# Graph attention: the second step's spread and added rows issued ahead of the wait for the exponential

## Chip, cores and metric

One core of one Trainium2 chip. The time is that of the whole program in device microseconds, the median of the runs. The profile is one execution with the hardware profiler on.

## What is computed

Four graph layers over 3125 nodes of 128 features and 100,000 edges, sorted by their target. The change is in the second layer, a GATv2 with four heads of 32, run three times. For each edge (`src`, `dst`):

```python
x_i, x_j = xl[dst], xr[src]
e = jax.nn.leaky_relu(x_i + x_j, NEG_SLOPE)
logit = jnp.einsum('ehc,hc->eh', e, att)
m = jax.ops.segment_max(logit, dst, num_segments=n)
ex = jnp.exp(logit - m[dst])
den = jax.ops.segment_sum(ex, dst, num_segments=n)
out = jax.ops.segment_sum(alpha[..., None] * x_j, dst, num_segments=n)
```

with `alpha = ex / (den[dst] + 1e-16)`. In the kernel the row that is gathered for an edge's source is weighted and summed; the row of its target is spread from the window of nodes that the edge points into.

## The kernel before

`attention` runs once for each of the three layers. A window is 125 nodes (25 of them). 125 edges are a tile, four tiles a quad (200 quads, the edges in order of their target). A step (a "team") is one quad against one window that it touches: 224 steps, in 14 blocks of 16 steps; a block's steps go in 4 groups of 4. The kernel works on two blocks at once: while the logits of step k are made, the rows of step c = k - 16 are weighted and summed.

What each engine does in a step:

- **POOL** (`gather_quads`) gathers the source rows of a quad, one indirect DMA for each tile, into a ring of 20 quads. **SP** (`pass_quads`) lets it go on when a quad's last step has been weighted, and tells TensorE (`here`) when a quad has landed.
- **TensorE**, `spread_rows` (L846): 12 matmuls (L854) take the target rows from three bf16 parts of the window's rows with a one-hot matrix `hot_t` into `zp`, one half of which belongs to even steps, one to odd; then two matmuls (L857, four records in the trace) add the gathered rows through an identity. `spread_rows(k + 1, ...)` is issued in step k, so it is one step ahead.
- **VectorE** makes the logits from `zp` (L999, L1003, L1006) and weights the rows of step c (L1014), adds finished sums (L1022), and makes one-hot matrices for picks (L968).
- **ScalarE** widens the one-hot of step c (L741), copies the weights' tail (L742) and issues the loads of one-hots.
- **TensorE**, `sum_rows` (L861): four matmuls (L868, eight records) sum the weighted rows of step c; `pick` (L871, L876) makes the rows of every fourth quad's last tile by a one-hot matmul over all 25 windows, in three cuts of 9, 8 and 8, instead of a gather.

Between two blocks stands the softmax of the block that has all its logits. It is a chain: TensorE transposes the logits (L886), VectorE scans them (L1032, L1033), TensorE turns the ends (L893), VectorE carries them over (L1041 to L1047), TensorE turns the carries (L897), VectorE subtracts the maximum (L1054 to L1060), ScalarE takes the exponential (L763, inside its `weigh`), TensorE transposes weights and maxima back (L906) and multiplies a small row (L907), which releases VectorE's copy into `tail` (L1064) and ScalarE's `fade` (L767). Then the next block starts: ScalarE lays out picked sources (L751), VectorE makes the first logits and the first weighted rows (L1014), and TensorE the first sum (L868).

In 12 of a layer's 14 softmaxes TensorE has one pick to fit in, `late_pick`: its first cut before the ends are turned, its second and third (32 records) behind the carries. The softmax of block 13 (counted from 1) has none, and that of block 14 ends the layer. Behind the pick, TensorE's sequencer reads the next four steps' places (quad, slot of the ring, window) into registers: `step_places`, 12 values in one load (L617). In the kernel before, the wait for the exponential and the transposes follow, and the moved call stands in `four_steps`, behind the softmax:

```python
places = step_places(nc, pe, g, BSTEPS * b + BSTEPS + 1) if more else None
hold(pe, exped, b + 1, held_up_too)
```

`hold` is a wait for a semaphore that the sequencer makes by itself before it goes on. The engines issue their instructions in the order of the program; nothing reorders them. The first step of a block has its rows spread before the softmax, so it is the second step's (16b + 1 of the layer) that are issued after it.

Of the kernel before, what the change touches and what calls it, by code (L numbers as in the profile page):

```python
# [31 lines left out]
BSTEPS = TEAMS // BLOCKS  # L32
BT = BSTEPS * HALF
SIDE_BLOCKS = BLOCKS // 2
GROUP = BSTEPS // 4
# [6 lines left out]
AHEAD = 4  # L42
# [380 lines left out]
def landed(i, dmas=1):  # L423

    return 16 * dmas * (i + 1)
# [189 lines left out]
def step_places(nc, eng, g, k, n=AHEAD):  # L615

    _, got = nc.values_load_multi_w_load_instructions(g.place[0:1, bass.ds(3 * k, 3 * n)], engines=(eng.engine,), min_val=0, max_val=QUADS - 1,  # L617
                                                      skip_runtime_bounds_check_because="prepare counts them from the step and its window")
    slots = [nc.s_assert_within(v, 0, RING - 1, skip_runtime_bounds_check_because="prepare takes it modulo the ring") for v in got[1::3]]
    wins = [nc.s_assert_within(v, 0, WIN - 1, skip_runtime_bounds_check_because="prepare counts them up from 0, one for each later window") for v in got[2::3]]  # L620
    return list(zip(got[0::3], slots, wins))
# [28 lines left out]
def attention(nc, g, table, xl, xr, ft, att, own_att, own_logit):  # L650
# [4 lines left out]
    with Scope(nc) as sc:  # L655
# [185 lines left out]
        @block.tensor  # L841
        def _(pe):
            begin(pe, spread, closed)
            pe.sem_inc(mixed, len(CUTS))

            def spread_rows(k, m, q, source):  # L846
                p = q % 2
                quad, at, w = source
                own = [parts[:, part, bass.ds(w, 1), :].rearrange("p w f -> p (w f)") for part in range(3)]
                pe.wait_ge(hot_t_in[q], landed(m))  # L850
                pe.wait_ge(summed, after(k, 2))
                for j in range(HALF):
                    for part in range(3):
                        pe.matmul(zp[:, p, j, 0:ROW], hot_t[:, q, j * P:(j + 1) * P], own[part], start=part == 0 and j % 2 == 0, stop=False, skip_group_check=True)  # L854
                hold(pe, here, (quad & 255) + 1, held_up_too)
                for half in range(2):
                    ins = pe.matmul(zp[:, p, 2 * half:2 * half + 2, 0:ROW], g.ident[0:P, 0:P], rows[:, bass.ds(at, 1), 2 * half:2 * half + 2, :].rearrange("p a j f -> p (a j) f"),  # L857
                                    start=False, stop=True, skip_group_check=True)
                ins.then_inc(spread, 1)

            def sum_rows(c, q):  # L861
                p = q % 2
                pe.wait_ge(made, after(c))
                pe.wait_ge(tailed, after(c))
                pe.wait_ge(weighted, after(c))
                pe.wait_ge(accd, after(c, 2))
                for j in range(HALF):
                    ins = pe.matmul(sums[:, p, 0:ACCW], hot32[:, p, j * P:(j + 1) * P], values[:, p, j, :], start=j == 0, stop=j == HALF - 1)  # L868
                ins.then_inc(closed, 1)

            def pick(t, r, bank=mixture):  # L871
                pe.wait_ge(noded, len(CUTS) * t + r + 1)
                if r == 0 and not (isinstance(t, int) and t == 0):
                    pe.wait_ge(evicted, t)
                for w in range(*CUTS[r]):
                    ins = pe.matmul(bank, hot_n[:, w, :], xr[:, w, :], start=w == 0, stop=w == WIN - 1)  # L876
                ins.then_inc(mixed, 1)

            def softmax(b, more=True, picked_by=None, late_pick=None):
                if picked_by is not None:  # L880
                    hold(pe, evicted, picked_by, held_up_too)
                if late_pick is not None:
                    hold(pe, noded, len(CUTS) * (late_pick + 1), held_up_too)
                hold(pe, summed, after(BSTEPS * b + BSTEPS - 1), held_up_too)
                for h in range(HEADS):
                    ins = pe.transpose(turn[0:BT, 0, h * P:(h + 1) * P], logit[:, :, h], g.ident[0:P, 0:P])  # L886
                ins.then_inc(turned, 1)
                if late_pick is not None:
                    hold(pe, accd, after(BSTEPS * b - 1), held_up_too)
                    pick(late_pick, 0, late)  # L890
                hold(pe, ends_ready, b + 1, held_up_too)
                for k in range(2):
                    ins = pe.transpose(turn[0:HEADS, 1, k * BT:(k + 1) * BT], ends[:, k, :], g.ident[0:BT, 0:BT])  # L893
                ins.then_inc(ends_turned, 1)
                hold(pe, carry_ready, b + 1, held_up_too)
                for k in range(2):
                    ins = pe.transpose(turn[0:BT, 1, 2 * BT + k * HEADS:2 * BT + (k + 1) * HEADS], carry_t[:, k, :], g.ident[0:HEADS, 0:HEADS])  # L897
                ins.then_inc(carry_turned, 1)
                if late_pick is not None:
                    for r in range(1, len(CUTS)):  # L900
                        pick(late_pick, r, late)
                places = step_places(nc, pe, g, BSTEPS * b + BSTEPS + 1) if more else None
                hold(pe, exped, b + 1, held_up_too)
                for n, t in enumerate((weight, mx)):
                    for h in range(HEADS):
                        pe.transpose(turn[0:P, n, h * BT:(h + 1) * BT], t[:, h, :], g.ident[0:BT, 0:BT])  # L906
                pe.matmul(sums[:, 0, 256:256 + HEADS], slot[:, :], delta[:, :], start=True, stop=True).then_inc(weights_turned, 1)  # L907
                if late_pick is not None:
                    hold(pe, evicted, late_pick + 1, held_up_too)
                return places  # L910

            def four_steps(b, i, places=None, picking=True):
                for q in range(AHEAD):
                    k = BSTEPS * b + AHEAD * i + q
                    if q or not (isinstance(i, int) and i == 0):
                        sum_rows(k - BSTEPS - 1, (q - 1) % AHEAD)
                    if places is None:
                        places = step_places(nc, pe, g, k + 1)
                    if picking and q:
                        pick(PER * b + i - IDLE + FIRST, q - 1)  # L920
                    spread_rows(k + 1, GROUP * b + i + (q + 1) // AHEAD, (q + 1) % AHEAD, places[q])

            for t in range(FIRST):
                for r in range(len(CUTS)):
                    pick(t, r)
            pe.wait_ge(own_ready, 1)
            spread_rows(0, 0, 0, step_places(nc, pe, g, 0, 1)[0])

            def spreads(i, picking):
                places = step_places(nc, pe, g, AHEAD * i + 1)  # L930
                for q in range(AHEAD):
                    if picking and q:
                        pick(i - IDLE + FIRST, q - 1)
                    spread_rows(AHEAD * i + q + 1, i + (q + 1) // AHEAD, (q + 1) % AHEAD, places[q])

            spreads(0, IDLE == 0)
            with pe.Fori(1, GROUP - 1) as i:
                spreads(i, True)
            spreads(GROUP - 1, False)

            with pe.Fori(1, LAST) as b:
                four_steps(b, 0, softmax(b - 1, picked_by=PER * b + FIRST - 1, late_pick=PER * b + FIRST - 1), IDLE == 0)
                with pe.Fori(1, GROUP - 1) as i:
                    four_steps(b, i)
                four_steps(b, GROUP - 1, None, False)
                sum_rows(BSTEPS * b - 1, AHEAD - 1)
            for b in range(LAST, BLOCKS):
                if b == LAST:
                    places = softmax(b - 1, picked_by=PICKS - 1, late_pick=PICKS - 1)
                else:  # L950
                    places = softmax(b - 1, picked_by=PICKS)
                four_steps(b, 0, places, False)
                with pe.Fori(1, GROUP) as i:
                    four_steps(b, i, None, False)
                sum_rows(BSTEPS * b - 1, AHEAD - 1)
            softmax(BLOCKS - 1, more=False)
            with pe.Fori(0, GROUP) as i:
                for q in range(AHEAD):
                    sum_rows(TEAMS - BSTEPS + AHEAD * i + q, q)
# [1932 lines left out]
```

## Time and profile before

| | us |
|---|---|
| median of 3 runs | 7199.69 |
| lowest, highest | 7174.41, 7213.34 |
| the profiled execution | 7214.41 |
| its span on the core | 7212.7 |
| TensorE busy (matmuls) | 5318.9 (74%) |
| VectorE busy | 4158.0 (58%) |
| GpSimd (POOL) busy | 3650.8 (51%) |
| ScalarE busy | 1525.0 (21%) |

The three attention layers with what lies between them take the stretch from about 1085 to 5645 us of the span. "Idle before" in a row is the time that the engine did nothing ahead of that instruction, and the name behind the arrow is what ended it. Matmuls overlap: the next one starts before the one ahead has ended, so the time from one row's start to the next row's start is what a group costs TensorE in a closed sequence. PEld is TensorE's load of weights, PEldq its sequencer.

### The profile page before, as it was taken

What the parts mean: (1) busy time and instruction counts of PE and PEld (TensorE: products, weight loads), DVE (VectorE), ACT (ScalarE), POOL (GpSimd) and SP (SyncE); (2) the same over time, 40 slices, a digit from 0 to 9 for tenths busy, and PEclk for the clock granted to TensorE, in tenths of its full rate; (3) what the DMA queues carried; (4) which work ended last, traced back from release to release, by engine and by line L of the source; (5) the groups of instructions that cost most, each with busy time, mean ns of one, the idle gap of its engine ahead of it and who ended that gap; (6) DMA issues with size and microseconds to landing.
All of it is one profiled execution on the core that took longest, in us unless ns stands there. A gap on an engine that the chain in (4) does not pass through costs nothing. (4 is left out here: it accounts for less than half of the span.)

```text
span 7212.7 us, 144041 instructions
## 1 busy us (share of the span) xinstructions
PE 5318.9 (74%) x38223; PEld 4489.8 (62%) x38224; DVE 4158.0 (58%) x8933; ACT 1525.0 (21%) x3777; POOL 3650.8 (51%) x3022
## 2 busy tenths in 40 slices
PE   7878856787877657788777567877787357888886
PEld 6754435677767547677666456777676245666665
DVE  8985136555656565556555665555555754555554
ACT  4753010111111101111111101111111102333334
POOL 0000006566666545566566265666566017676662
PEclk9988968898999878899888788988987678999997
DMA  6854512233333322233233222323233113333332
GB/s 171 218 143 118 149 45 69 72 88 78 83 80 83 90 67 74 74 85 82 75 77 86 77 68 74 88 77 80 74 83 87 42 50 86 99 98 99 99 98 75
DMA packets 697472, 642.34 MB, mean 89 GB/s; under 512 B 247063, under 2 KB 637612, under 8 KB 696540
## 3 DMA queue, kind: packets, MB, share of 16 engines
q0 software_dynamic: 240480, 224.74, 13.4%
q10 hardware_dynamic: 283209, 250.20, 12.0%
q1 hardware_dynamic: 173619, 165.34, 8.6%
q8 instruction: 87, 1.43, 0.1%
q14 instruction: 77, 0.63, 0.0%
HBM read 530.33 MB, written 106.38 MB: 88 GB/s over the span
## 5 line engine op out<-in xcount | busy, mean ns | idle before, releaser
L567 POOL DMA_INDIRECT rows<-row_table,now x2250 | 2769.3, 1231 | 2384.8 <-issue 1539.2
L999 DVE SCALAR_TENSOR_TENSOR z<-zp,own 125x512 f32<-125x512 f32 x672 | 463.1, 689 | 1370.4 <-PE zp L857 557.3
L868 PE MATMUL sums<-both,hot 125*125 125x137 f32 x5376 | 894.1, 312 | 450.1 <-DVE both L1014 128.1
L868 PEld LDWEIGHTS sums<-both,hot 125*125 125x125 f32 x5376 | 806.6, 210 | 614.3 <-issue 411.1
L567 POOL DMA_INDIRECT rows<-node_table,now x700 | 848.1, 1212 | 669.2 <-issue 608.9
L854 PE MATMUL zp<-parts,hot_t 125*125 x8100 | 695.0, 236 | 341.3 <-issue 315.9
L854 PEld LDWEIGHTS zp<-parts,hot_t 125*125 125x125 bf16 x8100 | 636.5, 147 | 391.9 <-issue 388.3
L857 PE MATMUL zp<-rows,ident 125*125 x2700 | 846.4, 434 | 33.5 <-issue 29.6
L876 PE MATMUL turn<-xr,ft 125*125 125x132 f32 x5700 | 814.8, 300 | 73.9 <-DVE ft L968 67.1
L876 PEld LDWEIGHTS turn<-xr,ft 125*125 125x125 f32 x5700 | 776.9, 210 | 96.6 <-DVE ft L968 69.7
L741 ACT CAST hot<-hot 125x500 f32<-125x500 bf16 x672 | 408.6, 608 | 1964.4 <-PE sums L868 459.3
L968 DVE TENSOR_TENSOR ft<-turn,nodes 125x1000 f32<-125x1000 f32 (+1 forms) x450 | 559.4, 1244 | 98.5 <-ACT turn L751 49.6
L1313 PE MATMUL mixture<-row_parts,at 125*125 125x384 bf16 x2500 | 539.1, 363 | 82.8 <-DVE at L1370 42.4
L857 PEld LDWEIGHTS zp<-rows,ident 125*125 125x125 f32 x2700 | 495.6, 205 | 126.8 <-issue 69.4
L1014 DVE TENSOR_TENSOR both<-rows,xl 125x512 f32 (+1 forms) x672 | 461.1, 687 | 83.2 <-PE sums L868 38.7
L1313 PEld LDWEIGHTS mixture<-row_parts,at 125*125 125x125 bf16 x2500 | 360.6, 152 | 206.7 <-issue 114.2
L1003 DVE TENSOR_REDUCE both<-z 125x16 f32<-125x512 f32 x672 | 456.5, 679 | 1.6
L1370 DVE TENSOR_TENSOR at<-spread_srcs,nodes 125x1625 bf16<-125x1625 f32 x200 | 356.7, 1785 | 167.6 <-remote 150.1
L1303 PE MATMUL zp<-own_parts,hot_t 128*125 x2688 | 270.2, 232 | 161.6 <-issue 141.3
L1407 DVE TENSOR_TENSOR pb<-zp,rows 125x512 f32<-125x512 f32 x224 | 154.6, 690 | 405.6 <-DMA rows<-picked_rows 325.1
L1303 PEld LDWEIGHTS zp<-own_parts,hot_t 128*125 128x125 bf16 x2688 | 220.2, 142 | 204.1 <-issue 201.6
L876 PE MATMUL sums<-xr,ft 125*125 125x132 f32 x1800 | 293.6, 335 | 66.9 <-issue 51.2
(466 smaller groups left out, 6072.7 us busy)
## 6 DMA issues: line engine op xcount, KB each, us to landing
hot_t<-hots_t ACTq DMA_DIRECT2D x902, 122.1 KB
hot<-hots ACTq DMA_DIRECT2D x896, 122.1 KB
counts<-pairs SPq DMA_DIRECT2D x55, 685.1 KB
rows<-row_table,now POOLq DMA_INDIRECT x2250
spread_slots<-slot_table POOLq DMA_DIRECT2D x56, 488.3 KB
hots_t<-hot_t SPq DMA_DIRECT2D x112, 218.8 KB
hots<-hot_dst SPq DMA_DIRECT2D x112, 218.8 KB
pairs<-cells SPq DMA_DIRECT2D x25, 685.1 KB
```

Of the source, the lines that this page charges most:

```text
L567: pool.indirect_dma_start(rows[:, q, j, :], None, table, bass.IndirectOffsetOnAxis(ap=now[:, n, lane + j:lane + j + 1], axis=0)).then_inc( ...
L741: act.copy(hot32[:, q % 2, :], hot[:, q, :]).then_inc(made, 1)
L854: pe.matmul(zp[:, p, j, 0:ROW], hot_t[:, q, j * P:(j + 1) * P], own[part], start=part == 0 and j % 2 == 0, stop=False, skip_group_check=True)
L857: ins = pe.matmul(zp[:, p, 2 * half:2 * half + 2, 0:ROW], g.ident[0:P, 0:P], rows[:, bass.ds(at, 1), 2 * half:2 * half + 2, :].rearrange(" ...
L868: ins = pe.matmul(sums[:, p, 0:ACCW], hot32[:, p, j * P:(j + 1) * P], values[:, p, j, :], start=j == 0, stop=j == HALF - 1)
L876: ins = pe.matmul(bank, hot_n[:, w, :], xr[:, w, :], start=w == 0, stop=w == WIN - 1)
L968: dve.tensor_tensor(hot_n[:, lo:hi, :], src, each(nodes[:, lo:hi], P), ALU.is_equal).then_inc(noded, 1)
L999: dve.scalar_tensor_tensor(out=z[:, p, :, :], in0=zp[:, p, :, 0:D], scalar=0.0, in1=rows_of(own_att, HALF), op0=ALU.max, op1=ALU.mult).the ...
L1003: dve.tensor_reduce(bent[:, p, :, :], z[:, p, :, :].rearrange("p j (h c) -> p j h c", h=HEADS), AX_X, ALU.add).then_inc(reduced, 1)
L1014: dve.tensor_tensor(values[:, q % 2, :, 0:D].rearrange("p j (h c) -> p j h c", h=HEADS), rows[:, bass.ds(at, 1), :, 0:D].rearrange("p a j ...
L1303: ins = pe.matmul(zp[:, p, j, :], hot_t[:, q, j * P:(j + 1) * P], own_parts[:, part, bass.ds(w, 1), :].rearrange("p w f -> p (w f)"), star ...
L1313: ins = pe.matmul(mixture[:, p, 0:3 * D], hot_n[:, w, :], row_parts[:, w, :, :].rearrange("p k f -> p (k f)"), start=w == 0, stop=w == WIN ...
```

## The change

`softmax` takes the spread of the second step's rows into itself, behind the register load and in front of the wait for the exponential; `four_steps` leaves out that call when it is handed places by the softmax. It applies wherever the softmax is followed by another block, 13 times in a layer.

```diff
@@ -899,7 +899,10 @@
                 if late_pick is not None:
                     for r in range(1, len(CUTS)):
                         pick(late_pick, r, late)
-                places = step_places(nc, pe, g, BSTEPS * b + BSTEPS + 1) if more else None
+                places = None
+                if more:
+                    places = step_places(nc, pe, g, BSTEPS * b + BSTEPS + 1)
+                    spread_rows(BSTEPS * b + BSTEPS + 1, GROUP * b + GROUP, 1, places[0])
                 hold(pe, exped, b + 1, held_up_too)
@@ -910,6 +913,7 @@
                 return places
 
             def four_steps(b, i, places=None, picking=True):
+                ahead = places is not None
                 for q in range(AHEAD):
                     k = BSTEPS * b + AHEAD * i + q
                     if q or not (isinstance(i, int) and i == 0):
@@ -918,7 +922,8 @@
                         places = step_places(nc, pe, g, k + 1)
                     if picking and q:
                         pick(PER * b + i - IDLE + FIRST, q - 1)
-                    spread_rows(k + 1, GROUP * b + i + (q + 1) // AHEAD, (q + 1) % AHEAD, places[q])
+                    if q or not ahead:
+                        spread_rows(k + 1, GROUP * b + i + (q + 1) // AHEAD, (q + 1) % AHEAD, places[q])
```

TensorE's order in the softmax, in the loop over blocks 1 to 11, from the last cut of the late pick on. `place` is the table of places, `turn`, `sums` and `zp` are PSUM tiles, `xl` holds the weights in this stage, `xr` the rows that the pick takes. Before:

```order
L876 MATMUL sums<-xr,ft 125x132 x8
L617 ISA
L617 TENSOR_LOAD place
L906 MATMUL turn<-ident,xl 125x64 x8
L907 MATMUL sums<-delta,slot 125x4
L850 REGISTER_ALU
L851 ISA
L854 ISA
L854 MATMUL zp<-parts,hot_t 125x132
```

And in the changed kernel (its L909 and L910 are L906 and L907 of before):

```order
L876 MATMUL sums<-xr,ft 125x132 x8
L617 ISA
L617 TENSOR_LOAD place
L850 ISA
L854 ISA
L854 MATMUL zp<-parts,hot_t 125x132
```

The spread now follows the register load, where the transposes stood. Further down the same sequence, from the last of the added rows on, to the block's first sum (`both` holds the weighted rows). Before:

```order
L431 REGISTER_ALU x2
L857 ISA
L857 MATMUL zp<-rows,ident 125x2x132
L857 ISA
L857 MATMUL zp<-rows,ident 125x2x132
L863 REGISTER_ALU
L866 REGISTER_ALU
L868 MATMUL sums<-both,hot_35 125x137 x4
```

And in the changed kernel:

```order
L857 ISA
L857 MATMUL zp<-rows,ident 125x2x132
L909 MATMUL turn<-ident,xl 125x64 x8
L910 MATMUL sums<-delta,slot 125x4
L863 ISA
L866 REGISTER_ALU
L868 MATMUL sums<-both,hot_35 125x137 x4
```

The transposes stand behind the whole of the spread, and the first sum directly behind the transposes.

## Rows read from the trace of the kernel before

**Rows 1.** The page's first line.

```profile
span 7212.7 us, 144041 instructions
```

**Rows 2.** Waits of TensorE: line, releaser: us in total, times, longest.

```profile
PE sums L868 <- DVE both L1014: 128.1, 39, 4.0
...
PE turn L906 <- ACT xl L763: 45.5, 21, 4.9
```

**Rows 3.** Line L1064 of VectorE: what ended its idle time (us, times).

```profile
  PE sums L907: 127.7, 42
```

**Rows 4.** Timeline at 4595 us: start, us, engine line op tiles [idle before].

```profile
4595.24 3.86 PE L876 MATMUL sums<-xr,ft 125*125 125x132 f32 x32
...
4599.42 0.62 ACT L763 ACTIVATE xl<-xl 64x500 f32<-64x500 f32 x1 [17.88 <-DVEq L1061]
...
4600.18 1.05 PE L906 MATMUL turn<-ident,xl 64*125 64x64 f32 x8 [1.08 <-ACT xl L763]
...
4601.58 0.42 DVE L1064 COPY xl<-turn 125x256 f32<-125x256 f32 x1 [2.25 <-PE sums L907]
...
4606.98 1.20 PE L868 MATMUL sums<-both,hot 125*125 125x137 f32 x8 [2.08 <-DVE both L1014]
...
4607.68 1.21 POOL L567 DMA_INDIRECT rows<-row_table,now  x1 [12.44 <-SPq L579]
```

**Rows 5.** Tile `place`, whole span and three windows: ns min/median/max, first and last start.

```profile
L617 PEldq TENSOR_LOAD <-place x171: 777/2925/3163, 1111.5 to 5583.2; - x171
...
L617 PEldq TENSOR_LOAD <-place x1: 2867/2867/2867, 4597.1 to 4597.1; - x1
...
L617 PEldq TENSOR_LOAD <-place x1: 2867/2867/2867, 1734.4 to 1734.4; - x1
...
L617 PEldq TENSOR_LOAD <-place x1: 2874/2874/2874, 2422.8 to 2422.8; - x1
```

**Rows 6.** Timeline at 1731 us.

```profile
1731.03 5.42 PE L876 MATMUL sums<-xr,ft 125*125 125x132 f32 x32
...
1735.22 0.62 ACT L763 ACTIVATE xl<-xl 64x500 f32<-64x500 f32 x1 [17.11 <-DVEq L1061]
...
1737.44 1.05 PE L906 MATMUL turn<-ident,xl 64*125 64x64 f32 x8 [0.99 <-issue]
```

**Rows 7.** Timeline at 1318 us, TensorE alone, to the block's first steps.

```profile
1318.49 6.87 PE L876 MATMUL sums<-xr,ft 125*125 125x132 f32 x32
1325.28 1.08 PE L906 MATMUL turn<-ident,xl 64*125 64x64 f32 x8
...
1332.47 2.18 PE L868 MATMUL sums<-both,hot 125*125 125x137 f32 x8 [4.02 <-DVE both L1014]
...
1338.37 0.86 PE L854 MATMUL zp<-parts,hot_t 125*125 x12
...
1340.00 1.10 PE L868 MATMUL sums<-both,hot 125*125 125x137 f32 x8
```

**Rows 8.** Timeline of TensorE at 2011 us, inside a block.

```profile
2011.84 1.03 PE L854 MATMUL zp<-parts,hot_t 125*125 x12 [2.23 <-issue]
...
2013.65 1.10 PE L868 MATMUL sums<-both,hot 125*125 125x137 f32 x8
```

**Rows 9.** Timeline at 2427 us, a softmax without a late pick.

```profile
2427.87 1.91 PE L906 MATMUL turn<-ident,xl 64*125 64x64 f32 x8 [4.88 <-ACT xl L763]
...
2430.21 1.58 PE L854 MATMUL zp<-parts,hot_t 125*125 x12
...
2431.59 2.06 PE L857 MATMUL zp<-rows,ident 125*125 x4
```

**Rows 10.** Windows: stretch, length, busy us of PE, PEld, DVE, ACT, POOL; granted clock; DMA.

```profile
2422.90:2433.60 10.70, 5.82 (x28) 4.71 (x26) 5.76 (x21) 1.52 (x4) 0.60 (x1) 0.50 0.04 10
...
1332.50:1334.60 2.10, 2.10 (x9) 2.10 (x10) 2.06 (x4) 0.00 (x0) 0.00 (x0) 0.50 0.30 68
...
4607.00:4608.20 1.20, 1.20 (x10) 1.20 (x11) 1.17 (x3) 0.00 (x0) 0.52 (x1) 1.00 0.31 32
```

## The prediction

> **What bounds the kernel now.** I read the waits of TensorE first, then one line of VectorE, then single blocks on the timeline, then the register loads of TensorE's sequencer, then the granted clock. The profiled execution took 7214.41 us with a span of 7212.7 us [rows 1]. It lies 14.7 us above the median of the three runs, 7199.69.
>
> Each of the three attention layers runs 14 softmaxes, 42 in all. A softmax is a chain over four engines: VectorE's scans, ScalarE's exponential (L763), TensorE's transposes of the weights (L906, L907), and then VectorE's copy out of PSUM (L1064). VectorE stood still ahead of that copy in all 42, and each time the one that ended its wait was TensorE's L907: 127.7 us together, 3 us each [rows 3]. So the moment at which the transposes start sets when a block goes on. What sets that moment differs. 21 of the 42 times the transposes waited for the exponential, for 45.5 us [rows 2]. Six of those are softmaxes without a late pick (blocks 13 and 14 of each layer), at some 4.9 us each, which leaves about 16 us for 15 softmaxes with one. In the other 21, all with a late pick, TensorE itself was late: the exponential was there and the transposes still weren't issued.
>
> The rows that the change moves, L854 and L857 of a block's second step, now run behind the transposes. The next work of TensorE is the first sum, L868, and it waits there for VectorE's weighted rows (L1014): 39 waits of this kind, 128.1 us, 3.3 us each [rows 2], beside 39 places (13 blocks, 3 layers) where the moved rows stand. So **the moved rows are free now**: TensorE has them done and then sits idle, 2.08 us in one block [rows 4] and 4.02 in another [rows 7].
>
> **The change part by part.** Nothing is added or taken away: 12 matmuls of L854 and 4 records of L857 (2 instructions) move, 39 times, from behind the transposes to a place between the register load (L617) and the wait for the exponential. No DMA moves, nor anything on the queues of SP or POOL. What the moved rows wait for is there early: their loads and gathers belong to steps whose data the ring got before the softmax, since the gathers stand still around it (12.44 us in one block [rows 4]), and the sum that they need (L1006) is the one that the softmax itself has waited for. I cost these waits at nothing; were one of them late, TensorE would hold the transposes back by as much, and a sum of such waits is in the upper end.
>
> The term is what stands behind the moved rows, the transposes. First, 36 softmaxes with a late pick (12 blocks, 3 layers):
>
> *Where the exponential decides now (15).* In the block at 4595 us the picks end at 4595.24 + 3.86 = 4599.10, the exponential at 4599.42 + 0.62 = 4600.04, and the transposes start at 4600.18, after an idle time of 1.08 us [rows 4]. That idle time looks like a place for the rows. But the sequencer of TensorE loads the next places there: a load of registers, 2.87 us long, from 4597.1 to about 4599.95 [rows 5]. The moved rows use these registers, so they can't start ahead of its end. In the block at 1731 us the same load runs from 1734.4 to 1737.27 [rows 5], and the first matmul behind it starts at 1737.44, 0.17 later [rows 6]. With 0.17, the rows would start at 4600.1, which is when the transposes start today. So they take the place of the transposes and push them by their own length. Behind an idle time that is 2011.84 to 2013.65, 1.81 us to the next matmul [rows 8]; in a closed row of matmuls it is 1338.37 to 1340.00, 1.63 us [rows 7]. I take 1.8: 15 x 1.8 = 27.0 us.
>
> *Where TensorE is late now (21).* Either the load ends last, as at 1737.27, when the exponential had ended at 1735.84 [rows 6], or the picks do, as in the block at 1318 us, which runs them at half the pace (6.87 us against 3.86) and starts the transposes with no gap at 1325.28 [rows 7]. In the first form the rows cost 1.8, in the second 1.63. I take 1.75 for both: 21 x 1.75 = 36.8 us.
>
> *Without a late pick (3).* At 2425 us TensorE waits 4.88 us for the exponential [rows 9], so the rows have time. The load runs from 2422.8 to 2425.7 [rows 5], the rows could start at about 2425.9, and at the half clock of that stretch [rows 10] they take 2430.21 to 2433.65, 3.44 us, some 3.3 to the next matmul [rows 9]. So the transposes start at 2429.2 instead of 2427.87: 3 x 1.3 = 4 us.
>
> What comes back: TensorE reaches the first sum with nothing left to do, but that sum waits for VectorE anyway. Gain 0. What hangs on the transposes shifts with them: L1064 and the rest of the softmax, VectorE's first weighing, SP's release of the ring and with it the gathers, which start again only then (POOL's wait of 12.44 us ends by SP at 4607.68, 0.7 us after the first sum has started [rows 4]). I see nothing in the block that is held by a time of its own, so the shift stays whole.
>
> Sum: 27.0 + 36.8 + 4 = 68 us. Against the profiled execution 7214 + 68 = 7282; against the median, **7268 us**, 0.94% slower. Ends: 1.63 for each of the 36 and nothing for the three gives 59, 7259; half the clock at the 21 late ones, 21 x 3.3 + 27 + 4 = 100, gives 7300.
>
> **The rivals.** *The load is hidden.* If the sequencer were far enough ahead of TensorE to finish the load while the picks run, the rows would start right behind the picks. At 4599.10 they would push the transposes by 0.56 (4599.10 + 1.64 - 4600.18), at the block of 1731 us by 0.65 (picks end at 1731.03 + 5.42 = 1736.45), at that of 1318 by 1.64, and without a pick not at all: 15 x 0.56 + 21 x 1.1 = 32 us, 7232. Against it: in the block at 1731 us the load began only 3.4 us into the picks, which take 5.42, and ended 0.8 us after them [rows 5, 6]. The Trainium skill, "TensorE: Matmul & The Clock Gate", in the table at its head, gives TensorE a queue of 64 entries with weight loads drawn ahead; the late picks are 32 matmuls with their 32 weight loads, so by it they would all be queued and the load hidden, with the 32 us of this rival, against 68 by the rows. No row shows that many entries ahead. Chance 0.05.
>
> *The shift is absorbed.* If a block were paced by gathers that run on through the softmax, its later waits would swallow what its start lost. For it: only that a block's later steps use rows which POOL gathers meanwhile. Against it: the gathers stop and wait for SP, which waits for that block's first weighing [rows 4]. By it less than half of the term is left, 0 to 34 us, in the middle 7217. Chance 0.08.
>
> *Faster.* The rows stand ahead of the first sum today. Where TensorE, not VectorE, is late at L868, taking them away lets the sums and the picks behind them start up to 1.8 us earlier, while a long wait for the exponential hides them: 39 x 1.8 = 70 us less, 7130. It decides where the idle time ahead of L868 falls to zero, and it is 3.3 us on average, with VectorE as what ends it [rows 2]. Chance 0.03.
>
> *The clock.* The change makes the idle time ahead of the first sum 1.8 us longer. At 1332.5 the granted clock was 0.50 and the first sum took 2.18 us, at 4607 it was 1.00 and 1.20 [rows 4, 7, 10]. If all first sums fell to the lower level of 1.2 GHz, that would cost up to 1 us at the 36, 7304. Against it: the idle time begins at the same moment as before, since the same matmuls stand ahead of it, and one of the two blocks shown is at the lower level already. The Trainium skill, same page, section "Why this matters for your kernels", advises against idle gaps between bursts of matmuls; by that advice this rival is what should happen. Chance 0.06.
>
> **How the numbers follow.** Forecast 0.78, load hidden 0.05, absorbed 0.08, faster 0.03, clock 0.06. The range reaches from the hidden load to the lower clock, 7228 to 7302. 0.5% is 36 us, about what a measurement of this kernel can tell from no change. Slower by more: nearly all of the forecast, and the clock, 0.83. Within 0.5%: hidden, absorbed and a tail of the forecast, 0.14. Faster: 0.03.
>
> **What would show it.** In the profile after, L854 stands between the picks and the transposes, starting about 0.2 us after the load ends. VectorE's wait ahead of its copy out of PSUM grows from 127.7 us by about 68. TensorE's idle time ahead of the first sum grows by the 1.8 us per block from 128.1 to about 195. The transposes wait for the exponential no more. It is wrong if the wait ahead of the copy stays near 128 (hidden), or grows while the time does not (absorbed), or if the time falls.

## The result, and the profile after

The change takes 7257.36 us in the median of 14 runs, the kernel before 7191.13 in 14 runs beside them, so the change takes 66 us more. The ratio is 1.0105, with a 95% interval of 1.0079 to 1.0132; it goes with the means of the runs, which lie 76 us apart, rather than with the medians (1.0092). By the interval the change costs 57 to 95 us. The profiled execution took 7266.24 us.

The page's first line, and the two waits of TensorE that the prediction spoke of (line and releaser: us in total, times, longest):

```profile
span 7264.5 us, 144107 instructions
```

```profile
PE sums L868 <- DVE both L1019: 203.4, 40, 5.8
...
PE turn L909 <- ACT xl L763: 14.7, 3, 4.9
```

VectorE's wait ahead of its copy out of PSUM (L1069, L1064 of before), with what ended it:

```profile
  PE sums L910: 206.2, 42
```

The transposes waited for the exponential 21 times [rows 2]; now only three times, in the softmax that ends each layer and has nothing moved into it (the prediction had left these out and said that they wait no more). The copy's wait grew from 127.7 us [rows 3] to 206.2, by 78.5. TensorE's wait at the first sum grew from 128.1 [rows 2] to 203.4. So TensorE does the same work, gives up at the transposes what it gets back as idle time one step later, and VectorE pays in between.

One block on the timeline (start, us, engine line op tiles, idle before), one in which the picks run at full pace, as the block at 4595 us did [rows 4]:

```profile
2146.83 3.86 PE L876 MATMUL sums<-xr,ft 125*125 125x132 f32 x32
...
2151.01 0.62 ACT L763 ACTIVATE xl<-xl 64x500 f32<-64x500 f32 x1 [15.88 <-DVEq L1066]
...
2151.89 1.03 PE L854 MATMUL zp<-parts,hot_t 125*125 x12 [1.20 <-issue]
...
2152.77 1.10 PE L857 MATMUL zp<-rows,ident 125*125 x4
...
2153.80 1.08 PE L909 MATMUL turn<-ident,xl 64*125 64x64 f32 x8
...
2155.22 0.42 DVE L1069 COPY xl<-turn 125x256 f32<-125x256 f32 x1 [4.30 <-PE sums L910]
...
2160.70 2.19 PE L868 MATMUL sums<-both,hot 125*125 125x137 f32 x8 [5.52 <-DVE both L1019]
...
2161.40 1.21 POOL L567 DMA_INDIRECT rows<-row_table,now  x1 [15.07 <-SPq L579]
```

The registers of its places (the tile `place` in that window; ns min/median/max, first and last start):

```profile
L617 PEldq TENSOR_LOAD <-place x1: 2869/2869/2869, 2148.6 to 2148.6; - x1
```

The load ends at 2148.6 + 2.87 = 2151.47. The spread starts 0.42 us later, and the transposes 1.91 us after it. The exponential had ended at 2151.63; the transposes start 2.17 us behind it, and VectorE's copy waits 4.30 us where it waited 2.25 in the block shown of before [rows 4]. The gathers start 0.7 us behind the first sum's start, as before, so they shift with it.

A block in which TensorE is late already, because its picks run at half the pace; then its load:

```profile
1735.74 5.53 PE L876 MATMUL sums<-xr,ft 125*125 125x132 f32 x32
...
1739.92 0.62 ACT L763 ACTIVATE xl<-xl 64x500 f32<-64x500 f32 x1 [15.97 <-DVEq L1066]
...
1742.07 1.05 PE L854 MATMUL zp<-parts,hot_t 125*125 x12 [0.80 <-issue]
...
1743.99 1.08 PE L909 MATMUL turn<-ident,xl 64*125 64x64 f32 x8
```

```profile
L617 PEldq TENSOR_LOAD <-place x1: 2868/2868/2868, 1738.8 to 1738.8; - x1
```

The load ends at 1741.67, the transposes start 2.32 us later. In the like block of before they started 0.17 us after it [rows 5, 6], so this block lost 2.15 us, where I had put 1.8.

### The profile page after: what moved, and what is told of

The parts are those of the page before. It is cut to its first block and busy times, and to the rows that moved or that the text cites. A ratio compares the mean times of both kernels' runs of the same rounds, so it can differ in the third digit from the quotient of the medians.

```text
span 7264.5 us, 144107 instructions
## 1 busy us (share of the span) xinstructions
PE 5316.4 (73%) x38223; PEld 4498.6 (62%) x38224; DVE 4157.7 (57%) x8933; ACT 1523.3 (21%) x3777; POOL 3660.8 (50%) x3022
## 5 line engine op out<-in xcount | busy, mean ns | idle before, releaser
L868 PE MATMUL sums<-both,hot 125*125 125x137 f32 x5376 | 898.5, 313 | 486.5 <-DVE both L1019 203.4
L854 PE MATMUL zp<-parts,hot_t 125*125 x8100 | 705.2, 238 | 388.3 <-issue 363.6
L854 PEld LDWEIGHTS zp<-parts,hot_t 125*125 125x125 bf16 x8100 | 643.6, 148 | 443.9 <-issue 440.2
L857 PE MATMUL zp<-rows,ident 125*125 x2700 | 858.7, 439 | 33.6 <-issue 29.0
L857 PEld LDWEIGHTS zp<-rows,ident 125*125 125x125 f32 x2700 | 504.8, 208 | 130.7 <-issue 72.1
```

## The experiments

The kernels below ran in three groups, and each group beside the kernel before on its own chip; the ratio is again not the quotient of the two medians. "Wait" is VectorE's wait ahead of the copy out of PSUM, us over the 42 softmaxes of the kernel's profiled execution. A line's number differs by a few from kernel to kernel.

| kernel | wait | median, us | before beside it | ratio, 95% interval |
|---|---|---|---|---|
| before | 127.7 | 7191.13 | | |
| the change | 206.2 | 7257.36 | 7191.13 | 1.0105 [1.0079, 1.0132] |
| e1: only one place loaded ahead | 155.8 | 7210.11 | 7192.28 | 1.0026 [0.9999, 1.0052] |
| e2: the moved rows twice | 262.7 | 7335.93 | 7192.28 | 1.0186 [1.0149, 1.0224] |
| e4: the rows ahead and behind | 205.0 | 7267.83 | 7192.28 | 1.0098 [1.0062, 1.0134] |
| e6: a cut of the pick behind | 119.3 | 7327.04 | 7192.28 | 1.0182 [1.0146, 1.0219] |
| e3: the rows back behind | 123.5 | 6777.23 | 6777.77 | 1.0009 [0.9982, 1.0036] |
| e5: the load behind too | 112.1 | 6749.53 | 6777.77 | 0.9956 [0.9926, 0.9985] |
| e7: e6 with a later store | 122.7 | 6775.02 | 6777.77 | 1.001 [0.9983, 1.0036] |
| e8: only the spread ahead | 164.2 | 6814.08 | 6777.77 | 1.0054 [1.0027, 1.008] |
| e9: the change again | 208.4 | 7241.03 | 7146.97 | 1.0134 [1.011, 1.0159] |
| e10: e5 again | 117.8 | 7151.37 | 7146.97 | 1.0 [0.9977, 1.0022] |

**e3, the rows back behind the transposes.** The call of the change stays in the softmax, but after the transposes.

```diff
-                    spread_rows(BSTEPS * b + BSTEPS + 1, GROUP * b + GROUP, 1, places[0])
                 hold(pe, exped, b + 1, held_up_too)
...
+                if more:
+                    spread_rows(BSTEPS * b + BSTEPS + 1, GROUP * b + GROUP, 1, places[0])
                 return places
```

> The changed kernel with the call moved inside the softmax to its end, behind the transposes: the rows stand where they stood before, in the changed program. Theory (the place of the rows is the whole of the loss): VectorE's wait ahead of its copy goes back to about 128 us and the time to 1.000 times that of before. Rival (something else in the changed program, as its longer or differently branched code, takes part): over 1.004.

The time is that of before, and the wait is 113.6 us (39 times) and 9.9 (3 times), 123.5 in all. So the cost is the place of the rows ahead of the transposes, not the code that carries it.

**e1, one place of four.** Only the second step's place is loaded ahead of its rows (3 values); the other three are loaded behind the transposes.

```diff
-                    places = step_places(nc, pe, g, BSTEPS * b + BSTEPS + 1)
+                    places = step_places(nc, pe, g, BSTEPS * b + BSTEPS + 1, 1)
...
+                if more:
+                    places += step_places(nc, pe, g, BSTEPS * b + BSTEPS + 2, AHEAD - 1)
                 return places
```

> The rows stay ahead of the wait for the exponential, but the register load in front of them brings one step's three values instead of twelve; the other three steps' are loaded behind the transposes. Theory (the load keeps the rows from the idle time ahead of the exponential): the rows start right behind the picks, and the transposes come 0.56 us later than before in the 15 blocks where the exponential decides, 1.0 to 1.65 in the 21 others and nothing without a late pick, some 35 us in all. VectorE's wait ahead of its copy: 127.7 + 35 = 163 us (206.2 with the change); time 1.005 times that of before. Rival (the load plays no part, the rows cost their length wherever they stand in front): wait near 206, time 1.010.

The two loads of one softmax, shortest and longest, and the picks and rows of that block:

```profile
L617 PEldq TENSOR_LOAD <-place x2: 766/1526/2287, 2151.5 to 2154.2; - x2
```

```profile
2148.11 5.38 PE L876 MATMUL sums<-xr,ft 125*125 125x132 f32 x32
...
2153.33 0.86 PE L854 MATMUL zp<-parts,hot_t 125*125 x12
...
2154.03 1.10 PE L857 MATMUL zp<-rows,ident 125*125 x4
...
2155.06 1.08 PE L909 MATMUL turn<-ident,xl 64*125 64x64 f32 x8
```

The short load ends at 2152.27, while the picks still run, and the rows follow the picks with no gap. In a block whose picks run at full pace (its exponential ends at 5109.93) the rows stand in the idle time, and the transposes start 0.62 us behind the exponential, against 2.17 in the change's block above and 0.14 before [rows 4]. The wait falls from 206.2 to 155.8, where I expected 163. Of the 78.5 us that the change adds to the wait, 50.4 hang on the long load, and 28.1 remain; the time fell with it, to 18 us above before (-1 to 37 by the interval). The rival of the hidden load had priced exactly this case at 32.

**e2, the rows twice.** The moved matmuls are issued a second time, directly behind the first, with the same rows in `zp` behind it.

```diff
-                    spread_rows(BSTEPS * b + BSTEPS + 1, GROUP * b + GROUP, 1, places[0])
+                    spread_rows(BSTEPS * b + BSTEPS + 1, GROUP * b + GROUP, 1, places[0], 2)
```

> The moved rows are issued twice over, ahead of the wait for the exponential; the second time writes the same sums again. Theory (what is put in front of the transposes is paid for in full): 39 x 1.65 = 64 us more than the change, so VectorE's wait ahead of its copy 206 + 64 = 270 us, and the time 1.019 times that of before. Rival (part of the shift is absorbed in the block): the wait still 270, the time 1.012 to 1.015. Rival (the loss is that of the clock after the longer idle time, not of the shift): the time stays at 1.010.

The wait rose by another 56.5 us, 1.45 us for each of the 39, and the time by about as much again as by the change: 143.6 us above before. The shift isn't absorbed, not even at twice its size. And the second turn cost less than the first (78.5 / 39 = 2.0 us each). It follows the first with no wait between them and pays for no start; that this is the reason is how I read it, and was not tried.

**e8, only the spread.** The 12 matmuls of L854 stay ahead of the transposes, the two of L857 go behind them.

```diff
-                    spread_rows(BSTEPS * b + BSTEPS + 1, GROUP * b + GROUP, 1, places[0])
+                    spread_rows(BSTEPS * b + BSTEPS + 1, GROUP * b + GROUP, 1, places[0], adds=False)
...
+                if more:
+                    spread_rows(BSTEPS * b + BSTEPS + 1, GROUP * b + GROUP, 1, places[0], spreads=False)
```

> Of the moved rows only the 12 matmuls that spread them (L854) stand ahead of the wait for the exponential; the added rows (L857) stay behind the transposes. Theory (the shift is as long as what stands in front): 0.87 us of matmuls and 0.1 for the registers in the 36 blocks with a late pick, nothing in the three without, some 35 us, so VectorE's wait ahead of its copy is about 163 us and the time 1.005 times that of before. Rival (it is the wait for the landed quad between the two parts that holds TensorE back): the wait falls back to about 130 us, the time to 1.001.

The spread is about half of the rows' time (0.88 of 1.91 us in the change's block at 2146 us), and it has about half the cost: the wait is 164.2 (160.8 and 3.4), 40.7 above that of e3 on the same chip, and the time is 36.3 us above before. The wait for the landed quad stands behind the transposes here, so the rival, that it is this wait that holds TensorE back, is out.

**e4, the rows ahead and behind.** The rows stay ahead of the transposes and are issued once more behind them, with the semaphore raised by the second turn. TensorE so loses its longer idle time ahead of the first sum, and keeps the rows in front of the transposes. It tells the price of the clock from that of the place.

```diff
-                    spread_rows(BSTEPS * b + BSTEPS + 1, GROUP * b + GROUP, 1, places[0])
+                    spread_rows(BSTEPS * b + BSTEPS + 1, GROUP * b + GROUP, 1, places[0], False)
...
+                if more:
+                    spread_rows(BSTEPS * b + BSTEPS + 1, GROUP * b + GROUP, 1, places[0])
```

> The moved rows are issued ahead of the wait for the exponential and once more behind the transposes, where they stood before, so that TensorE's idle time ahead of the first sum is as short as before (128 us in all instead of 203). Theory (the shift of the transposes is the loss): the wait ahead of the copy stays near 206 us and the time at 1.010 times that of before. Rival (the longer idle time lets the clock fall for the sums and picks behind it, and that is part of the loss): the first sum takes 1.45 us on average as before instead of 1.75, and the time falls to 1.004 to 1.007.

In the change, the first sum of the block shown above ran at a granted clock of 0.50, the lower level (window: length, busy us of PE, PEld, DVE, ACT, POOL, granted clock, DMA share, GB/s):

```profile
2160.70:2162.90 2.20, 2.20 (x9) 2.20 (x10) 2.17 (x4) 0.00 (x0) 1.21 (x1) 0.50 0.24 70
```

In e4, the same block:

```profile
2165.60 0.91 PE L854 MATMUL zp<-parts,hot_t 125*125 x12
...
2171.19 1.20 PE L869 MATMUL sums<-both,hot 125*125 125x137 f32 x8 [3.74 <-DVE both L1022]
```

```profile
2171.20:2172.40 1.20, 1.20 (x10) 1.20 (x11) 1.17 (x3) 0.00 (x0) 0.52 (x1) 1.00 0.30 24
```

The idle time ahead of the first sum went from 5.52 to 3.74 us, and the sum from 2.19 us at 0.50 to 1.20 at 1.00. This block stands for many: read off the timeline for all 42 softmaxes, the first sum took 2.16 to 2.19 us in every one with the change, 1.85 on average before and 1.58 in e4. An idle time of 3.7 us doesn't settle the level, as sums behind it ran at either, in the kernel before too. The waits at the first sum in e1 and in e4:

```profile
PE sums L868 <- DVE both L1021: 205.9, 42, 5.8
```

```profile
PE sums L869 <- DVE both L1022: 138.3, 42, 4.0
```

The time of e4 stays at 1.0098, where the rival of the clock wanted 1.004 to 1.007; the interval, 1.0062 to 1.0134, just reaches into that. e1 says more: it has the whole of the longer idle time, and its first sums took 2.16 to 2.19 us in every softmax too, yet its time rose by 18 us, less than its wait. So the clock did fall, and cost nothing that can be measured.

**e5 and e10, the load behind.** The kernel before, with the register load behind the transposes too.

```diff
-                places = step_places(nc, pe, g, BSTEPS * b + BSTEPS + 1) if more else None
                 hold(pe, exped, b + 1, held_up_too)
...
-                return places
+                return step_places(nc, pe, g, BSTEPS * b + BSTEPS + 1) if more else None
```

> The kernel before with the register load alone moved behind the transposes, in front of the spread that uses it. Theory (behind picks at the full clock the load holds the transposes back): in the 13 blocks where TensorE's idle time ahead of them is put down to issue (0.24 to 1.02 us, 8.7 us together) they come at the end of the picks, so VectorE's wait ahead of its copy falls from 127.7 to about 119 us; the rows now come 2.9 us later, which fits into the 3.7 us ahead of the first sum. Time 0.999, which is within what can be measured. Rival (the rows are late for the first sum then): the wait falls, the time rises to over 1.003.

> The kernel before with the register load behind the transposes, once more. If it is faster than the kernel before, as the run of e5_load_behind has it (0.9956, 0.9926 to 0.9985): again 0.993 to 0.999, with the copy's wait near 115 us against some 128. If that was chance: 0.999 to 1.003.

The wait fell by about 10 us each time, to 112.1 and 117.8. The time was 28 us less in the first and 4 us more in the second (0.9977 to 1.0022). The wait alone would make 0.17% against e3 on the same chip, and 0.14% in the second, each inside its interval. The first interval lies below 1 and the second, of the same edit, holds it; a gain isn't shown.

**e6 and e7, still less ahead of the transposes.** Two attempts at the opposite of the change: the last cut of the late pick goes behind the transposes. In e6 ScalarE's store of the picked rows then stands behind its `fade`, in front of the next layout; in e7 it stands behind the layout, and the moved rows follow the cut.

```diff
-                    for r in range(1, len(CUTS)):
-                        pick(late_pick, r, late)
+                    pick(late_pick, 1, late)
...
                 if late_pick is not None:
+                    pick(late_pick, 2, late)
```

> The kernel before, with two more things put behind the transposes instead of in front: the register load, and the late pick's last cut (16 of 32 matmul records); ScalarE stores the picked rows behind its fade instead of in front. Theory (what stands in front of the transposes decides): in the 21 blocks where TensorE is late the transposes come 1.3 us earlier, at the exponential's end, so the wait ahead of the copy falls from 127.7 to about 100 us, and the time by 28 us, 0.996 times that of before. Rival (TensorE's work moved behind the transposes is late for the first sum or for VectorE's one-hots): the wait falls the same, the time doesn't.

> As e6_cut_behind, but ScalarE stores the picked rows only behind the next block's layout of sources, and TensorE waits for that store's copy behind the spread instead of in front of it. Theory (the loss of e6_cut_behind is ScalarE's: its store stood in front of the layout that VectorE's one-hots wait for): the time from VectorE's copy to its first logits, 6.99 us on average there, goes back to 3.7 to 4.0, and the kernel falls from 1.018 to between 0.994 and 1.000 of the time before. Rival (TensorE's cut and load behind the transposes are themselves late for the first sum): it stays over 1.005.

e6 missed: 135 us slower than before, with a wait of 119.3 where I expected 100. Waits of VectorE at its one-hot matrices, which need ScalarE's layout, in e6:

```profile
DVE ft L967 <- ACT turn L751: 167.5, 36, 5.0
```

and in e7:

```profile
DVE ft L973 <- ACT turn L751: 49.9, 36, 4.4
```

The store held up the layout behind it on ScalarE: 117.6 us more of waiting in 36 blocks, most of the 135. In e7 the time is that of before, without a gain. In e7 the exponential decides in every softmax:

```profile
PE turn L904 <- ACT xl L763: 109.8, 42, 5.2
```

So TensorE is never late there, and yet the copy waits 122.7 us, as long as e3's. One block of e7, from the remaining cut on, and the window of its transposes:

```profile
1290.18 2.06 PE L876 MATMUL sums<-xr,ft 125*125 125x132 f32 x16
...
1294.55 0.62 ACT L763 ACTIVATE xl<-xl 64x500 f32<-64x500 f32 x1 [14.81 <-DVEq L1066]
...
1295.31 1.91 PE L904 MATMUL turn<-ident,xl 64*125 64x64 f32 x8 [3.07 <-ACT xl L763]
```

```profile
1295.00:1297.00 2.00, 1.69 (x8) 1.72 (x8) 0.00 (x0) 0.17 (x1) 1.70 (x2) 0.52 0.26 45
```

TensorE stood idle for 3.07 us, and the transposes took 1.91 us at a granted clock of 0.52, against 1.08 in the blocks above: the early start is spent on slow transposes. Over the 42 softmaxes the transposes of e7 start 6.1 us behind the ends of the exponential, those of e3 28.4, which is 22.3 us earlier; from their start to the copy e7 takes 86.8 us and e3 65.3, which is 21.5 us longer. So the slow transposes take back almost all of it. No run had this order with the transposes at the full clock.

**e9, the change again.**

> The changed kernel once more, beside the kernel with the load behind. Theory (the shift of the transposes, some 79 us in the copy's wait, is carried whole into the time): the time rises by 65 to 80 us over the kernel before on the same chip, whatever that chip's own time is (1.010 at 7190 us, 1.010 to 1.012 at 6780). Rival (how much is carried depends on how fast the blocks' steps run): less than 40 us or more than 100.

The wait is 208.4 us, 80.7 above that of before, and the time 94 us above that of before: 79 to 114 by its interval. I had expected 65 to 80, which is too little, and the first comparison gave 57 to 95. Both intervals hold the 81 us that the wait grew by.

## Why the prediction came out as it did

- **The bound.** The copy out of PSUM sets when a block goes on. Over the kernels that moved it, its wait and the time grew together: by 78.5 and 66 us in the change, by 135 and 144 in e2, by 77 and 76 in e4, by 41 and 36 in e8, by 28 and 18 in e1. In e6 the time rose without this wait, by ScalarE's delay behind it. This step held.
- **The rows were free where they stood.** e3 puts them back there and has the time of before; TensorE's wait at the first sum took up what left its front, 128.1 to 203.4 us, where I had written about 195. It held.
- **The sequencer's load holds the rows.** I had read from its rows that the load ends as late as the exponential, so the idle time of 1.08 us [rows 4] was no place for them. e1 shows it: with the load shortened, 50 of the 78.5 us are gone. In the change's block at 2146 us the load began 1.8 us into picks of 3.86, with some (3.86 - 1.8) / 0.12 = 17 of 32 matmuls ahead of TensorE. The Trainium skill, "TensorE: Matmul & The Clock Gate", in the table at its head, gives a queue of 64 entries with weight loads drawn ahead; by that the 32 matmuls with their weight loads would all be queued and the load hidden in every block. The trace doesn't agree: of the blocks of before that are shown only that at 1318 us, with picks of 6.87 us, started its transposes with no gap [rows 7], and on its whole timeline 8 of the 36 with a late pick.
- **What the rows cost: the term that was too small.** I took 1.75 to 1.8 us for each of the 36, as if the rows took the transposes' place with the same 0.17 us behind the load. They start 0.40 to 0.42 behind it, and then take 1.91 or 1.92 to the transposes. That is 2.15 more than before in the late block shown, and 2.03 in the one at 2146 us (2.17 behind the exponential, against 0.14 [rows 4]). Read off the timeline for all 36 softmaxes with a late pick, the transposes start 106.9 us behind the ends of the exponential, against 31.8 before: 75.1 us, or 2.09 each. The other three add 4.2, which makes 79.3. The wait grew by 78.5, where my sum was 68. The reason for the later start is read from the program, not tried: the spread's own waits and register steps stand in front of its first matmul. In the first of the three softmaxes without a pick the rows ran at half the clock, as I had read from the like block of before [rows 9]. The line below the block is the exponential in that block of before:

```profile
2443.41 1.60 PE L854 MATMUL zp<-parts,hot_t 125*125 x12 [3.06 <-issue]
...
2444.76 0.62 ACT L763 ACTIVATE xl<-xl 64x500 f32<-64x500 f32 x1 [15.90 <-DVEq L1066]
2444.81 2.06 PE L857 MATMUL zp<-rows,ident 125*125 x4
...
2446.80 1.94 PE L909 MATMUL turn<-ident,xl 64*125 64x64 f32 x8
```

```profile
2427.10 0.62 ACT L763 ACTIVATE xl<-xl 64x500 f32<-64x500 f32 x1 [17.35 <-DVEq L1061]
```

  The transposes start 2446.80 - 2445.38 = 1.42 us behind the exponential, and before it was 2427.87 [rows 9] - 2427.72 = 0.15. That is 1.27 us later; I had 1.3, so this term was right.
- **The shift stays whole.** e2 and e9 leave no room for a block that swallows it. The median rose by 66 us, close to the forecast's 68, though the wait rose by more than my sum. The means rose by 76, which is what the wait gives; the interval of the rise holds all of these, and e9 gave 94. That the median met the forecast so closely is luck: the term was some 11 us too small, and the spread of the runs hid it.
- **The clock.** Its rival had the event right and the price wrong: with the change every first sum took the 2.2 us of the lower level, and no price of it can be told from the times of e4, where fewer do, and of e1, where all do. What TensorE had done before was to stand idle, for 5.5 us against 3.7 in e4. The Trainium skill, "TensorE: Matmul & The Clock Gate", section "Why this matters for your kernels", advises against idle gaps between bursts of matmuls; the trace agrees that the clock falls (0.50 in the block shown), and e1 and e4 show no cost of it at this place, where VectorE is what the block waits for. In e7 the slow matmuls are the transposes themselves, which VectorE waits for.

## What to carry to other kernels

An engine's idle time in front of a wait is a place for work only if what that work needs is there at the start of the gap; a register load on the engine's own sequencer counts among it. Work that is free behind a wait costs its full length in front of it, and its start too, wherever the engine is late already. Before filling or emptying a gap, look at who waits for the first instruction behind it, and at what stands behind a moved instruction on the other engines' queues (e6).

## What was not expected of the hardware

- The price of a load of registers from `place` on TensorE's sequencer follows the count of values: 0.77 us for 3, 2.29 for 9, 2.87 for 12, some 0.24 to 0.26 us each.
- The same program took 7192 us on one chip and 6778 on another (medians of the kernel before), 6% apart. VectorE's wait for spread rows was 557 us in the profile of before and 372 in that of e3 on the faster chip; why isn't shown. Kernels are comparable only beside the kernel before on the same chip.
- Taking work from in front of the transposes gave nothing: at 0.52 of the clock they took 1.91 us instead of 1.08 (e7).
